# A Mamba-like block with a chosen FFN: x of blocks 3 to 7 loaded in a second, transposed layout

## The diff under test

For blocks 3 to 7 the host gives x a second time, shifted by one step and transposed (`xt`, eight chunks of 128 channels x 512 columns per block, 256 KB each). The natural-layout x is still loaded, for the statistics, which move to the A/B stage (after units 6, 8, 10, 12). GpSimd's factors of the 512 columns are stored to DRAM and read back on all partitions (`rb`, in the place of `xn`). VectorE then multiplies each chunk in place and adds the second factor into `xnT`, during the C/Z stage. The normalisation by ScalarE and the transposes of these blocks go away; their PSUM waits change with them.

In the first block the first three U chunks are tapped for sequence 0 alone as soon as that half is multiplied, and later for sequence 1 alone; U's first half of chunk 1 goes ahead of a transpose tile, the halo copy of block 1 one chunk earlier, and GpSimd issues the weight loads 2 and 3 after the third x tile.

```diff
@@ -28,7 +28,11 @@
 NPH = NIT - 1
-XPAIR = [1, 3, 5, 6]
+XAPP = [(), (0, 1), (2, 3), (), (4,), (5,), (6,), (7,)]
+XSTAT = (6, 8, 10, 12)
@@ -513,7 +533,9 @@
                 if m == 0:
-                    e.wait_ge(a_xt, 5 * (it + 1))
+                    e.wait_ge(a_xt, halo_done(it))
+                    if it > 2:
+                        e.wait_ge(v_xa, xapp(it + 1))
                     if it == NIT - 1:
@@ -537,8 +559,7 @@
                                  xt[:, k, s, :], start=(k == 0), stop=(k == 7))
-                if s == 1:
-                    i.then_inc(pe_u, 1)
+                i.then_inc(pe_u if s else pe_uh, 1)
             def dt_unit(it, m, n, k0=0, k1=16):
@@ -616,8 +637,8 @@
             u_half(0, 0)
+            u_half(1, 0)
             x_tile(0, 2)
-            u_half(1, 0)
             x_tile(0, 3)
@@ -721,8 +742,6 @@
                         x_tile(2, (p - 3) // 2)
-                    if 0 < ph < NPH - 1 and p in XPAIR:
-                        x_tile(it + 1, XPAIR.index(p))
             last = NIT - 1
@@ -758,11 +777,41 @@
                 stats(1, q, a[:, 0:512], a[:, 512:1024])
+            def taps_first(m):
+                b = u_bank(0, m)
+                acc = mt(xs, u_ring(0, m), 0, T)
+                e.wait_ge(a_ch, m + 1)
+                e.scalar_tensor_tensor(acc, bank(b)[:, 0:T], cwsb[:, 3 * m:3 * m + 1], acc,
+                                       op0=ALU.mult, op1=ALU.add).then_inc(v_ch, 1)
+                e.wait_ge(v_ch, 2 * m + 1)
+                e.scalar_tensor_tensor(acc, bank(b)[:, 2:2 + T],
+                                       cwsb[:, 3 * m + 2:3 * m + 3], acc,
+                                       op0=ALU.mult, op1=ALU.add).then_inc(v_ch, 1)
+            def x_chunk(it, k):
+                j = xapp(it) + k
+                a = slot(x1, k % 4, NW)
+                r = rb[:, :].rearrange("p (t j) -> p j t", j=2)
+                c = T - 1 if it == NIT - 1 else T
+                dst_ = xnT[it % 2][:, :].rearrange("p (k s w) -> p k s w", s=NSEQ, w=W)
+                if k == 0:
+                    e.wait_ge(r_in, 16 * (it - 2))
+                e.wait_ge(xt_in[k % 4], 16 * (j // 4 + 1))
+                e.tensor_tensor(a, a, r[:, 0, :], op=ALU.mult).then_inc(v_xm, 1)
+                e.wait_ge(v_xm, j + 1)
+                e.tensor_tensor(dst_[:, k, :, 2:2 + c], seqs(a)[:, :, 0:c],
+                                seqs(r[:, 1, :])[:, :, 0:c], op=ALU.add).then_inc(v_xa, 1)
             def taps(it, m):
                 b = u_bank(it, m)
-                acc = seqs(slot(xs, u_ring(it, m), NW))
-                u2 = ps[:, b * 512:(b + 2) * 512].rearrange("p (s w) -> p s w", s=NSEQ)
+                s0 = 1 if n < 3 else 0
+                acc = seqs(slot(xs, u_ring(it, m), NW))[:, s0:2, :]
+                u2 = ps[:, b * 512:(b + 2) * 512].rearrange("p (s w) -> p s w",
+                                                            s=NSEQ)[:, s0:2, :]
                 e.wait_ge(a_cc, n + 1)
@@ -984,6 +1033,8 @@
                 if ph == 0:
+                    for m in range(3):
+                        taps_first(m)
                     for m in range(16):
@@ -1057,6 +1108,8 @@
                             o_sum(1, 3)
+                    if 0 < ph < NPH - 1 and m in XSTAT:
+                        x_stats(it + 1, XSTAT.index(m))
                     for b in blocks(ph):
@@ -1067,8 +1120,11 @@
                 for p in range(8):
-                    if it + 1 < NIT and p in XPAIR:
-                        x_stats(it + 1, XPAIR.index(p))
+                    if ph == 0 and p in (1, 3, 5, 6):
+                        x_stats(2, (1, 3, 5, 6).index(p))
+                    if 0 < ph < NPH - 1:
+                        for k in XAPP[p]:
+                            x_chunk(it + 1, k)
                     for m in (2 * p, 2 * p + 1):
@@ -1122,16 +1178,20 @@
                 else:
-                    c = 127 if it == NIT - 1 and half == 1 else 128
                     lo = 2 + 128 * half
-                    e.activation(dstv[:, :, s, lo:lo + c], src[:, :, 0:c],
+                    e.activation(dstv[:, :, s, lo:lo + 128], src,
                                  AF.Identity).then_inc(a_xt, 1)
                 b = xnT[it % 2][:, :].rearrange("p (c w) -> p c w", w=W)
-                e.wait_ge(a_xt, 5 * it + 4)
+                if it < 3:
+                    e.wait_ge(a_xt, 5 * it + 4)
+                elif it == 3:
+                    e.wait_ge(a_xt, 15)
+                else:
+                    e.wait_ge(v_xa, xapp(it))
                 e.activation(b[:, :, 0:2], a[:, :, T:T + 2],
@@ -1176,6 +1236,15 @@
                 e.activation(wslot(n), stg[i % NS], AF.Exp).then_inc(a_wx, 1)
+            def u_first(m):
+                e.wait_ge(pe_uh, m + 1)
+                if m == 0:
+                    e.wait_ge(const_in, 32)
+                e.activation(mt(xs, u_ring(0, m), 0, T), bank(u_bank(0, m))[:, 1:1 + T],
+                             AF.Identity, bias=cbsb[:, m:m + 1],
+                             scale=cwsb[:, 3 * m + 1:3 * m + 2]).then_inc(a_ch, 1)
             def u_acts(it, m):
@@ -1186,10 +1255,13 @@
                         e.wait_ge(a_u, 16 * it + m - 2)
-                    e.activation(seqs(slot(xs, u_ring(it, m), NW)), u2[:, :, 1:1 + T],
-                                 AF.Identity, bias=cbsb[:, m:m + 1],
+                    s0 = 1 if it == 0 and m < 3 else 0
+                    e.activation(seqs(slot(xs, u_ring(it, m), NW))[:, s0:2, :],
+                                 u2[:, s0:2, 1:1 + T], AF.Identity, bias=cbsb[:, m:m + 1],
                                  scale=cwsb[:, 3 * m + 1:3 * m + 2]).then_inc(a_cc, 1)
                 if m > 0:
+                    if it == 0 and m <= 3:
+                        e.wait_ge(v_ch, 2 * m)
                     e.wait_ge(v_conv, 2 * (16 * it + m - 1) + 2)
@@ -1213,9 +1285,12 @@
             x_norm(0, 2)
+            u_first(0)
             x_norm(0, 3)
             x_turned(0, 3)
+            u_first(1)
+            u_first(2)
             for ph in range(NPH):
@@ -1224,9 +1299,10 @@
                             x_norm(1, (m - 5) // 2)
-                        if m in (8, 10, 12, 14):
+                        if m in (8, 10, 12):
                             x_turned(1, m // 2 - 4)
-                        if m == 14:
+                        if m == 13:
+                            x_turned(1, 3)
                             halo(1)
@@ -1293,9 +1369,6 @@
                 elif it + 1 < NIT:
-                    for t in range(4):
-                        x_norm(it + 1, t)
-                        x_turned(it + 1, t)
                     halo(it + 1)
@@ -1384,8 +1457,11 @@
                                     op1=ALU.add).then_inc(g_x0, 1)
-                if q < 3:
-                    load_cast(q + 1)
+                if q == 0:
+                    load_cast(1)
+                if q == 2:
+                    load_cast(2)
+                    load_cast(3)
             for i in range(4, 7):
@@ -1441,11 +1517,10 @@
                     round_xs(it, m)
+                    if it + 1 < NIT and m in XSTAT:
+                        norm(1, x_ord(it + 1, XSTAT.index(m)))
                     if it == 2 and m in (1, 3):
                         ff_consts(6 + m // 2)
-                if it + 1 < NIT:
-                    for t in range(4):
-                        norm(1, x_ord(it + 1, t))
             c = 4 * (NIT - 1)
@@ -1461,9 +1536,37 @@
                 r = min(128, L - lo)
-                e.wait_ge(a_x1, q - 2)
+                if it == 2:
+                    e.wait_ge(a_x1, q - 2)
+                elif t >= 2:
+                    e.wait_ge(v_s[1], 3 * (q - 2) + 3)
+                elif it == 3:
+                    e.wait_ge(a_x1, xn_done(2, t + 2))
+                else:
+                    e.wait_ge(v_xa, xapp(it))
                 e.dma_start(slot(x1, t % 2, DM)[0:r, :],
                             xin[s, lo:lo + r, :]).then_inc(x_in[t % 2], 16)
+            def put_factors(it, t):
+                q = x_ord(it, t)
+                e.wait_ge(g_l[1], 3 * q + 3)
+                e.dma_start(s_r[it % 2, 256 * t:256 * (t + 1)].rearrange("(p j) -> p j", j=2),
+                            st(1, q, 15, 17)).then_inc(r_out, 16)
+            def get_factors(it):
+                e.wait_ge(r_out, 64 * (it - 2))
+                if it > 3:
+                    e.wait_ge(v_xa, xapp(it))
+                else:
+                    e.wait_ge(pe_x, x_ord(2, 3) + 1)
+                e.dma_start(rb[:, :], s_r[it % 2].partition_broadcast(128)).then_inc(r_in, 16)
+            def load_xt(it, k):
+                if k < 4:
+                    e.wait_ge(v_s[1], 3 * x_ord(it, 3) + 3)
+                else:
+                    e.wait_ge(v_xa, xapp(it) + k - 3)
+                e.dma_start(slot(x1, k % 4, NW), xtin[it, k]).then_inc(xt_in[k % 4], 16)
             def load_h(it, g):
@@ -1541,13 +1644,21 @@
```

(56 more changed lines are left out.)

## The program it belongs to

```python
xz = layernorm(x) @ W_in.T                      # x: [16, 2048, 1024]
u, z = split(xz, 2)                             # 2048 channels each
u = silu(conv3(u) + conv_b)                     # taps at t-1, t, t+1 of each channel
delta = softplus(u @ W_dt.T)
dA = exp(delta @ (-exp(A_proj)).T); dBu = (delta @ B_proj.T) * u
xs[t] = dA[t] * xs[t-1] + dBu[t]                # scans over the 2048 steps
ds[t] = ds[t-1] + u[t] * xs[t]                  # ds[-1] = 1
y = (xs @ C_proj) * z * ds
h = x + layernorm(y @ W_out.T)
e = argmax(log_softmax(logits) - log(-log(uu)))
out = h + layernorm(layernorm(h) @ W[e] + b[e])
```

## The kernel as it stood

| what | value |
|---|---|
| median time of 3 runs | 2640.06 us |
| profiled execution, time / span of its slowest core | 2638.83 / 2637.2 us |
| TensorE matmuls busy | 2595.2 us (98%) |
| VectorE / ScalarE / GpSimd busy | 1254.6 / 599.3 / 344.8 us |
| chain of waits: TensorE / DMA / VectorE / ScalarE | 94 / 3 / 1 / 1% |
| L526, U matmuls: busy, idle before | 231.1, 6.5 us |
| L373, transposes of x: count | 264 |
| DMA queue 1: share of 16 engines | 41.3% |

### Profiler output for the unedited kernel

The page is one execution under the profiler, slowest core; times in us unless marked ns, Lnnn a source line. Parts: engine busy times, 40 slices in busy tenths (PEclk is TensorE's granted clock), DMA queues, the critical chain, the costliest instruction groups (busy, mean ns, idle before and its releaser), DMA issues.

```text
span 2637.2 us, 37604 instructions; the slowest of 8 cores (2630.0 to 2637.2 us)
## 1 busy us (share of the span) xinstructions
PE 2595.2 (98%) x13328; PEld 1282.5 (49%) x13328; DVE 1254.6 (48%) x1904; ACT 599.3 (23%) x847; POOL 344.8 (13%) x756
## 2 busy tenths in 40 slices
PE   6999999999999999999999999999999999999998
PEld 5544444445444455444554445544455444554443
DVE  5305654236346435364444644446353453545624
ACT  6542210004321014200242002420134101341002
POOL 2101112102111100110011100011010110101102
PEclk9999999999999999999999999999999999999999
DMA  7987769944435543555335553355533545335440
GB/s 193 206 217 196 183 152 190 202 131 95 145 113 177 173 145 104 162 169 184 133 97 169 170 192 108 120 164 170 195 103 114 175 153 188 108 114 173 146 158 33
DMA packets 110458, 403.58 MB, mean 153 GB/s; under 512 B 12740, under 2 KB 12740, under 8 KB 108228
## 3 DMA queue, kind: packets, MB, share of 16 engines
q1 hardware_dynamic: 97460, 360.79, 41.3%
q0 software_dynamic: 12816, 40.38, 10.2%
HBM read 382.25 MB, written 58.72 MB: 167 GB/s over the span
## 4 chain that ended last, share of the span: by engine, by line
PE 94%; DMA 3%; DVE 1%; ACT 1%; issue 1%; SPq 0%; DVEq 0%; ACTq 0%
PE ps L558 17%; PE ps L585 16%; PE ps L598 16%; PE ps L572 16%; PE ps L413 8%; PE ps L611 8%; PE ps L526 7%; PE ps L463 4%; DMA wr<-s_w 2%; DMA wf_sb<-x 1%; PE ps L483 1%; PE ps L444 0%; PE ps L373 0%; DVE xs L767 0%; ACT xs L1189 0%
## 5 line engine op out<-in xcount | busy, mean ns | idle before, releaser
L558 PE MATMUL ps<-act,wr 128*128 128x512 bf16 x2048 | 451.1, 379 | 1.1 <-DVE xs L770 1.1
L598 PE MATMUL ps<-act,wr 128*128 128x512 bf16 x1792 | 402.3, 379 | 1.0 <-DMA wr<-s_w 1.0
L585 PE MATMUL ps<-act,wr 128*128 128x512 bf16 x1536 | 348.9, 380 | 2.6 <-DMA wr<-s_w 2.6
L572 PE MATMUL ps<-act,wr 128*128 128x512 bf16 x1536 | 347.2, 379 | 0.0
L558 PEld LDWEIGHTS ps<-act,wr 128*128 128x128 bf16 x2048 | 199.3, 98 | 236.3 <-issue 1.9
L923 DVE TENSOR_TENSOR db<-ps,act 128x512 f32<-128x512 f32 x128 | 88.5, 692 | 426.0 <-PE ps L585 426.0
L598 PEld LDWEIGHTS ps<-act,wr 128*128 128x128 bf16 x1792 | 174.1, 98 | 208.1 <-issue 1.5
L585 PEld LDWEIGHTS ps<-act,wr 128*128 128x128 bf16 x1536 | 150.7, 98 | 185.3 <-issue 5.4
L572 PEld LDWEIGHTS ps<-act,wr 128*128 128x128 bf16 x1536 | 150.2, 98 | 180.8
L526 PE MATMUL ps<-xnT,wr 128*128 128x258 bf16 x2000 | 231.1, 274 | 6.5 <-DVE xs L770 4.3
L611 PE MATMUL ps<-xnT,wr 128*128 128x512 bf16 x1024 | 233.9, 380 | 0.0
(11 more groups left out here) (122 smaller groups left out, 2200.3 us busy)
## 6 DMA issues: line engine op xcount, KB each, us to landing
wr<-s_w SPq DMA_DIRECT2D x480, 512.0 KB, 3.5
s_w<-wr SPq DMA_DIRECT2D x80, 512.0 KB, 8.4
wr<-wst POOLq DMA_DIRECT2D x64, 512.0 KB, 10.1
h<-x SPq DMA_DIRECT2D x32, 512.0 KB, 5.4
o<-h SPq DMA_DIRECT2D x31, 512.0 KB, 5.2
h<-wst SPq DMA_DIRECT2D x11, 1024.0 KB, 6.9
x<-x SPq DMA_DIRECT2D x22, 512.0 KB, 5.4
ffs<-wst SPq DMA_DIRECT2D x5, 1024.0 KB, 6.5
```

The lines of the kernel that those rows point to most:

```text
L558: i = e.matmul(bank(dt_bank(it, m)), wt(n, k), mt(ud[it], k), start=(k == 0), stop=(k == 15))
L572: i = e.matmul(bank(A_BANK[j % 3]), wt(n, k), mt(dl[it], k), start=(k == 0), stop=(k == 15))
L585: i = e.matmul(bank(B_BANK[j % 3]), wt(n, k), mt(dl[it], k), start=(k == 0), stop=(k == 15))
L598: i = e.matmul(bank(A_BANK[c_ring(it, m)]), wt(n, k), mt(xh[it], k), start=(k == 0), stop=(k == 15))
```

## Forecast, written ahead of the run

The prediction took TensorE, busy for 98% of the span, to bound the kernel: 2640 us less 8.8 for transposes and 3 for the start gave 2628 us, between 2619 and 2640 us.

## On the chip

Run time went down by 0.73%.

The changed kernel takes 2620.95 us (median of 5 runs) beside 2639.99 us for the kernel before: ratio 0.9927, 95% interval 0.9916 to 0.9939. In some executions half of the cores show a lower granted clock and the time is some per cent longer; the ratio, and every time and ratio under Experiments, leave these executions out. The profiled execution's slowest core spans 2618.7 us, 18.5 us less than before; the mean of the eight cores falls by 17.6 us. TensorE is now busy for 2580.3 us (99%), VectorE for 1305.9, ScalarE for 553.4; L396, the transposes of x, has 104 instructions in place of 264.

The account below looks back on a forecast made before the run.

Parts of the forecast that it names:

- within 2%: Whole kernel: new time within 2% of the old, chance 0.95; faster by over 2% 0.01, slower by over 2% 0.04.
- the sum: Whole kernel: 2640 - 8.8 (transposes) - 3 (start) = 2628 us.
- TensorE's transposes: Blocks 3 to 7: twenty x tiles of eight transposes removed, 0.44 us each, 8.8 us, fully on the path.
- The added work: VectorE: statistics, 1.6 us a tile, fit A/B idle of 2.14; sixteen 0.7 us operations per block fit C/Z gaps of 4.96.
- The feared way of the factors through DRAM: It holds up the queue issuing weights: TensorE waits some 6 us in each of five blocks, 2658 us; no separate chance.
- The start: First U chunks: tapping by sequence and earlier halo copy return about half of 6.5 us of TensorE waits; counted as 3 us.
- give or take a microsecond: Start: the reordered weight loads may gain or lose a microsecond.
- the wait for VectorE's second tap: First U chunks: TensorE waits 4.3 us in five pieces for VectorE's second tap.
- The halo's 2.2 us: Start: TensorE waits 2.2 us for block 1's halo copy, to be shortened by copying one chunk earlier.
- traffic only: DMA: 2.5 MB more per block is to be moved, while the engines are shown about half busy.

## Looking back

### Why the prediction was right, and where its sum was short

The measured time, 2620.95 us, lies inside the range of 2619 to 2640 us that was given, near its low end, and the change came out within 2%, as was held most likely. Of the gain, 19 us, the sum had 12.

**The main cause: TensorE's transposes.** The prediction said that the kernel is bound by TensorE and that each of the 20 tiles of eight transposes taken from it gives back the 0.44 us between its first transpose and the next matmul, 8.8 us in all. That was right. The five C/Z stages that held four tiles each shortened by 1.79 us (8.9 us), and when the transposes were put back as dead work in the changed kernel, with all else as changed, the five stages went back to 91.9 us from 90.1 and the time from 2621.0 to 2629.0 us. The 0.61 us that the profile shows for the group is not its price: the records overlap, and the spacing of the starts is.

**The added work is free.** The prediction had the statistics of a tile, 1.6 us, just fit into VectorE's 2.14 us of idle time per unit of the A/B stage, and the new multiplications and additions into the C/Z stage's gaps. Both held: VectorE still waits 0.30 us for TensorE behind the statistics, an operation takes 0.69 us where 0.7 was estimated, and the A/B stages of blocks 3 to 5 took 110.5 us as before. The feared way of the factors through DRAM did not hold up TensorE: no stage of blocks 2 to 6 grew by more than 0.2 us.

**The start was sized wrongly, and for the wrong reason.** The prediction gave 3 us, half of TensorE's 6.5 us of waits for the taps and for the halo, to tapping by sequence and the earlier halo copy, and let the order of the weight loads "give or take a microsecond". With the start's edits alone put into the kernel before, it took 2633.5 us beside 2638.7, 5 to 6 us less. Of the 4.0 us that the first U stage lost in the changed kernel, the order of the weight loads is worth about 2.1, the earlier halo copy 1.6, and 0.4 is left for tapping by sequence with the new order of the U halves, which was not run alone. The failed step is reading the wait for VectorE's second tap as VectorE's work. On one core VectorE stood for 3.3 us at the statistics of block 1 because x had not landed, and the taps queued behind them: the cause lay two waits back, in the order of the loads at the start, where weights that were not needed yet went ahead of x. With those two weight loads moved alone, no core's VectorE waited for this x, TensorE's longest wait for the taps fell from up to 4.25 us to 1.02 on every core, and the kernel took 2635.6 us beside 2638.4 (ratio 0.9988, 0.9977 to 1.0000).

The halo's 2.2 us were read as a wait that goes when its cause goes. With the halo copy moved alone, TensorE waited about 1.2 us for the taps right behind it, and only 0.4 us came back on the cores whose clock had stayed up; the time did not differ by what can be told (ratio 0.9996, 0.9985 to 1.0007). What the prediction left out is the clock: behind the wait of 2.2 us it fell to 0.50 on six of eight cores, where the next 256 matmuls took 30.3 to 30.4 us in place of 28.8, and a list of waits does not show that. U of block 2 also shortened, by 1.1 us: behind a wait of 1.95 us for VectorE the clock fell on four of eight cores, and 16 matmuls took 5.3 us in place of 3.6; with all the start's edits that wait is mostly 1.67 us, and the clock fell on no core. Why that wait shrank, and why a core's clock falls behind a wait or not, stays open: with the same wait of 1.95 us it fell on four cores in some kernels that do not have all of these edits and on one in others.

**A term was missing: 3.5 us in block 6.** The prediction took the moved loads of natural-layout x as traffic only. The last block's two odd tiles have 127 rows; around the first of them the DMA engines together moved 25 to 29 GB/s for stretches of microseconds, the weights landed after 14.3 us (median) in place of 3.6, TensorE idled 2.6 us in block 6's A/B stage on the slowest core, and the clock fell behind that. With these two loads cut into 112 and 15 rows in the kernel before, block 6's excess of 4.6 us vanished (A/B from 113.9 to 110.5 us, C/Z from 93.1 to 91.9), and the kernel took 2633.8 us beside 2638.7. The change keeps the 127-row loads but issues them earlier; block 6's A/B stage then stands 1.1 us above the others and its C/Z stage not at all. The trace of the changed kernel puts this rest behind them too: weights issued after each of the two loads still land after up to 25.5 us, and the waits for weights that are left, 0.2 to 1.6 us on five of the eight cores, stand some 30 us behind them. No clock falls behind these shorter waits. That cutting the loads would take the rest away was not tried. The page of the kernel before held the hint: a wait of 2.6 us for `wr<-s_w` ahead of the B matmuls (L585). On each of the eight cores it is the only wait for weights among the 128 B units of the run.

The parts add up: with the part on x alone the kernel took 2626.5 and 2627.1 us, about 12 us less than before, and with the start alone 2633.5 us, 5 to 6 less; together that is 17 to 18 us of the 19. In the profiled executions the mean span of the cores fell by 12.2 and 5.5 us beside 17.6 for the whole change. About 4 us of the 17.6, an estimate, is the clock: it fell behind a wait in 19 places of the kernel before, counted over the eight cores, and in none of the changed kernel. The prediction had no term for it.

### What to carry to other kernels

When one engine is busy for 98% of the span, price what you take off it by the spacing of starts around it in the stage where it stands: here that came back to the tenth of a microsecond, and the engine that took the work over had idle time of that size in the same stage. Follow a wait for an engine one step further, to what that engine itself waited for: a load that arrives late shows up as slow taps. Look at the granted clock behind each wait, since a gap of 2.2 us cost 1.6 more. And look up a wait that stands in one block and not in its like: here two odd-sized loads, of 127 rows, held up a stream of weights and together cost half as much (4.6 us) as twenty tiles of transposes (8.9 us).

### What the runs showed of the hardware

A load of 127 rows (508 KB) left the DMA engines together at 25 to 29 GB/s for stretches of microseconds, and 512 KB weight loads around it landed after 14.3 us, four times as late as with the load cut into 112 and 15 rows. The granted clock fell to 0.50 (1.2 GHz) behind idle gaps of only 1.95, 2.2 and 2.6 us in an otherwise full stream, and cost about 1.6 us each time; equal gaps on other cores, at the same place, left it at 1.00, and behind the same 2.2 us it fell on six, five, two and two of eight cores in four traces.
